# A two-layer graph network block: h tile by tile, ones counted late, weights split by ScalarE and VectorE, the last block's products in column halves

**Profiler page.** How to read it: one execution, slowest core, us unless ns; L and a number is a source line. 1 busy time by engine, 2 the same in 40 slices (tenths; PEclk the granted TensorE clock), 3 DMA queues, 4 the chain that set the end, 5 groups by cost and what they waited for, 6 DMA issues and landing times.

```text
span 85.9 us, 1629 instructions; the slowest of 8 cores (84.5 to 85.9 us)
## 1 busy us (share of the span) xinstructions
PE 71.2 (83%) x416; PEld 36.2 (42%) x416; DVE 60.2 (70%) x115; ACT 60.5 (70%) x83; POOL 44.7 (52%) x103
## 2 busy tenths in 40 slices
PE   1996599973999999999999999899999689992100
PEld 0332354421555555555555555355555234451100
DVE  3037999999797979999797979364641095588640
ACT  1520977499999999999998956999940799333300
POOL 4616475765323223569898897989950000543500
PEclk9999999999999999999999999999999999999955
DMA  0898999999999999999999700000000000003151
GB/s 0 176 248 241 318 263 283 327 311 335 354 315 351 318 309 372 326 337 332 336 325 179 98 6 0 0 0 4 4 4 8 4 0 8 0 0 122 45 211 38
DMA packets 5717, 14.83 MB, mean 173 GB/s; under 512 B 708, under 2 KB 1860, under 8 KB 5572
## 3 DMA queue, kind: packets, MB, share of 16 engines
q1 hardware_dynamic: 5556, 14.44, 55.3%
q10 hardware_dynamic: 144, 0.21, 1.0%
HBM read 13.80 MB, written 0.85 MB: 171 GB/s over the span
## 4 chain that ended last, share of the span: by engine, by line
PE 24%; DMA 24%; POOL 17%; SPq 17%; issue 6%; ACT 4%; DVE 4%; POOLq 0%; DVEq 0%; ACTq 0%
DMA w_raw<-w 24%; SPq L232 9%; SPq L236 7%; PE psum L518 5%; POOL w_lo L294 5%; PE psum L522 5%; PE psum L519 5%; PE psum L553 3%; POOL w_hi L291 3%; POOL w_raw L288 3%; PE psum L558 3%; PE psum L554 3%; POOL rstd L280 3%; ACT h_hi L354 1%; POOL nmr L283 1%
## 5 line engine op out<-in xcount | busy, mean ns | idle before, releaser
L518 PE MATMUL psum<-a_hi,h_hi 128*128 128x416 f16 x104 | 35.2, 339 | 3.7 <-ACT h_hi L354 1.9
L519 PE MATMUL psum<-a_lo,h_hi 128*128 128x416 f16 x104 | 35.2, 339 | 0.0
L522 PE MATMUL psum<-a_hi,h_lo 128*128 128x416 f16 x104 | 20.7, 339 | 0.4 <-DVE h_lo L430 0.4
L342 ACT ACTIVATE psum<-x,nmr,rstd 128x512 f32<-128x512 f32 x25 | 18.5, 770 | 2.8 <-POOL nmr L283 2.6
L397 DVE BATCH_NORM_STATS2 bn<-x 128x6 f32<-128x512 f32 x26 | 16.8, 683 | 3.7 <-DMA x<-x_own 3.5
L430 DVE TENSOR_TENSOR h_lo<-psum,h_hi 128x1024 f16<-128x1024 f32 (+1 forms) x14 | 15.5, 1110 | 4.9 <-ACT h_hi L354 4.9
L276 POOL TENSOR_SCALAR var_eps<-mv 128x2 f32<-128x2 f32 (+1 forms) x18 | 3.8, 212 | 27.5 <-DVE mv L403 14.2
L518 PEld LDWEIGHTS psum<-a_hi,h_hi 128*128 128x128 f16 x104 | 10.1, 97 | 14.4 <-issue 7.1
L410 DVE SCALAR_TENSOR_TENSOR a_lo<-adjT,a_hi 128x832 f16<-128x832 f32 (+1 forms) x15 | 13.6, 904 | 3.3 <-ACT a_hi L363 3.2
L363 ACT ACTIVATE a_hi<-adjT 128x832 f16<-128x832 f32 (+1 forms) x15 | 11.9, 794 | 3.5 <-DMA adjT<-adjT_own 3.5
L354 ACT ACTIVATE h_hi<-psum 128x1024 f16<-128x1024 f32 (+1 forms) x14 | 13.1, 933 | 1.3
(11 more groups left out here) (55 smaller groups left out, 54.4 us busy)
## 6 DMA issues: line engine op xcount, KB each, us to landing
x<-x_own SPq DMA_DIRECT2D x11, 512.0 KB, 15.5
adjT<-adjT_own SPq DMA_DIRECT2D x11, 416.0 KB, 17.8
w_raw<-w SPq DMA_DIRECT2D x1, 1024.0 KB, 20.4
x<-x_own SPq DMA_DIRECT2D x3, 256.0 KB, 5.9
out<-rows_out SPq DMA_DIRECT2D x3, 256.0 KB, 2.2
adjT<-adjT_own SPq DMA_DIRECT2D x3, 208.0 KB, 6.6
x<-x_own SPq DMA_DIRECT2D x2, 128.0 KB, 3.9
bias<-b SPq DMA_DIRECT2D x1, 256.0 KB, 20.2
```

The costliest lines, as they stand in the source:

```text
L342: nc.scalar.activation(h32[t % H_RING], x[:, t, :], ACT.Relu, bias=nmr[:, t:t + 1], scale=rstd[:, t:t + 1]).then_inc(h_made, 1)
L518: nc.tensor.matmul(g_acc[c], hi, a_hi[:, t % RING, :], start=(t == 0), stop=False)
L519: nc.tensor.matmul(g_acc[c], hi, a_lo[:, t % RING, :], start=False, stop=False)
L522: return nc.tensor.matmul(g_acc[c], h_lo[:, t % RING, c * P:(c + 1) * P], a_hi[:, t % RING, :], start=False, stop=(t == T - 1))
```

**Old kernel.**

| what | value |
|---|---|
| median of 3 timed runs | 88.25 us (86.64 to 88.27) |
| profiled execution, slowest core | span 85.9 us (the cores: 84.5 to 85.9) |
| own timing of the profiled execution | not given apart from its span |
| TensorE busy | 71.2 us, 83% of the span |
| VectorE, ScalarE, GpSimd busy | 60.2, 60.5, 44.7 us |
| ScalarE idle before the Relu of a tile (L342), for nmr | 2.6 us in all |
| counts of ones by ScalarE in the loop, two tiles each | 8 of 979 ns |
| DMA | 14.83 MB, queues near full until about 48 us |

**Reference program.**

```python
def _layernorm(x, axis=-1, eps=1e-05):
    m = jnp.mean(x, axis=axis, keepdims=True)
    v = jnp.var(x, axis=axis, keepdims=True)
    return (x - m) / jnp.sqrt(v + eps)

def reference(x, adj, L0_gnn_weight, L0_gnn_bias, ...):      # x 3327x512, adj 3327x3327, float32
    h = jnp.maximum(_layernorm(x, axis=-1), 0.0)
    x = x + adj @ (h @ L0_gnn_weight) + L0_gnn_bias
    h = jnp.maximum(_layernorm(x, axis=-1), 0.0)
    x = x + aggregator_factor @ h       # attention over the listed pairs where the mask allows them
    return x
```

**Modification.**

- h is made in steps of one tile: spread, variance, scales, h, h_hi and h_lo each for one tile. adj keeps its steps (four single ones, then pairs). x is loaded in eight single tiles and then pairs, ahead of the adj that needs it; half of the first x tile is issued by ScalarE's queue.
- GpSimd takes nmr straight from the mean (one operation with two scalars) and drops minus_mean. The first tile's h is made in SBUF by VectorE, its high part in halves by VectorE and ScalarE.
- Nine tiles are counted in the loop, one at a time, from tile 9 on; 12 tiles are counted behind g_hi and 5 behind block 0.
- The weights are loaded last. ScalarE makes w_hi in tiles 19 to 22, VectorE w_lo after its last tile. GpSimd adds the bias within the loop.
- The last two tiles' low products are ordered by chunk, and g_done follows each chunk. One small Copy stands ahead of ScalarE's wait for it.
- The last 32 rows are multiplied right behind block 0, and their joined spread in the midst of block 1. Block 2 goes in two column halves, from product to Relu, and its halves are stored from two queues. Eps now goes into the variance by three added columns of the aggregate (a block with a count of EPS * D), so GpSimd makes one power only. h2 of the blocks goes to SBUF, where it went to PSUM.

The diff, cut to its core:

```diff
+X_LOADS, X_LOAD_OF = spans([1] * 8 + [2] * 9)
+A_LOADS, A_LOAD_OF = spans([1] * 4 + [2] * 11)
+A_STEPS, A_STEP_OF = spans([1] * 4 + [2] * 11)
 LEAD = 2
-COUNTS = {4: (0, 2), 5: (2, 2), 6: (4, 2), 8: (6, 2), 9: (8, 2), 10: (10, 2), 12: (12, 2), 13: (14, 2)}
-LATE_COUNTS = [(16, 10)]
+COUNTS = {9: (0, 1), 11: (1, 1), 13: (2, 1), 15: (3, 1), 17: (4, 1), 18: (5, 1), 23: (6, 1), 24: (7, 1), 25: (8, 1)}
+LATE_COUNTS = [(9, 12), (21, 5)]
 CHUNKS = [*COUNTS.values(), *LATE_COUNTS]
+WEIGHT_STEPS = [19, 20, 21, 22]
+BIAS_STEPS = [15, 18, 21]
 RING = 8
 H_RING = 4
-WARM_UP = 16
-W_LOAD = 9
-W_STEP = 9
...
+        own["products"] = [[(slice(0, D), psum[:, C, :])], [(slice(0, D), psum[:, C + 1, :])],
+                           [(slice(0, HALF), psum[:, C + 2, 0:HALF]), (slice(HALF, D), psum[:, C + 3, 0:HALF])]]
...
         def sync_loads(sp):
-            for half in range(len(HALF_COLS)):
-                load_first_x(sp, half)
-            load_x(1)
-            load_x(2)
-            load_adj(1)
-            load_x(3)
-            load_adj(2)
-            load_x(4)
-            load_adj(3)
-            load_x(5)
-            for g in range(4, len(LOADS)):
-                load_adj(g)
-                if g + 2 < len(LOADS):
-                    load_x(g + 2)
-                if g == W_LOAD:
-                    sp.dma_start(w_raw[:], dram["w0"]).then_inc(w_in, 16)
+            load_first_x(sp, 0)
+            loaded = 1
+            for g, (t, n) in enumerate(A_LOADS):
+                while loaded < len(X_LOADS) and X_LOADS[loaded][0] <= t + n - 1 + LEAD:
+                    load_x(loaded)
+                    loaded += 1
+                if g > 0:
+                    load_adj(g)
             sp.dma_start(bias[:], dram["b0"].rearrange("(a d) -> a d", a=1).broadcast_to([P, D])
                          ).then_inc(bias_in, 16)
+            sp.dma_start(w_raw[:], dram["w0"]).then_inc(w_in, 16)
...
             pool.wait_ge(half_made, 1)
-            for s, (t, n) in enumerate(STEPS):
-                scales(pool, t, n, s, H_SCALE ** -2)
-                if 0 <= s - W_STEP < C:
-                    split_weight(s - W_STEP)
-            pool.wait_ge(bias_in, 16)
-            for b in range(LAST):
-                nc.gpsimd.tensor_tensor(x1[:, b, :], x[:, b, :], bias[:], ALU.add).then_inc(bias_added, 1)
+            for t in range(T):
+                of = slice(t, t + 1)
+                pool.wait_ge(var_done, t + 1)
+                nc.gpsimd.tensor_scalar(var_eps[:, of], mv[:, t, 1:2], EPS, H_SCALE ** -2, ALU.add, ALU.mult
+                                        ).then_inc(eps_added, 1)
+                pool.wait_ge(eps_added, t + 1)
+                nc.gpsimd.tensor_tensor(rstd[:, of], var_eps[:, of], minus_half[:], ALU.pow).then_inc(rstd_done, 1)
+                if t > 0:
+                    pool.wait_ge(rstd_done, t + 1)
+                    nc.gpsimd.tensor_scalar(nmr[:, of], mv[:, t, 0:1], rstd[:, of], -1.0, ALU.mult, ALU.mult
+                                            ).then_inc(stat_done, 1)
+                if t in BIAS_STEPS:
+                    b = BIAS_STEPS.index(t)
+                    pool.wait_ge(bias_in, 16)
+                    nc.gpsimd.tensor_tensor(x1[:, b, :], x[:, b, :], bias[:], ALU.add).then_inc(bias_added, 1)
...
+            def make_h(t):
+                act.wait_ge(stat_done, t)
+                if t >= H_RING:
+                    act.wait_ge(h_lo_made, t - H_RING + 1)
+                nc.scalar.activation(h32[t % H_RING], x[:, t, :], ACT.Relu, bias=nmr[:, t:t + 1],
+                                     scale=rstd[:, t:t + 1]).then_inc(h_made, 1)
+
+            def h_high(t):
+                ring_free(t)
+                act.wait_ge(h_made, t)
+                nc.scalar.activation(h_hi[:, t % RING, :], h32[t % H_RING], ACT.Copy).then_inc(h_hi_made, 1)
+
+            load_first_x(act, 1)
             load_adj(0, act)
             act.wait_ge(constants, 1)
             nc.scalar.activation(sign[:, 0, 0:1], ones[:], ACT.Copy)
             adj_high(0)
-            act.wait_ge(stat_done, 1)
-            nc.scalar.activation(h_hi[:, 0, :], x[:, 0, :], ACT.Relu, bias=nmr[:, 0:1],
-                                 scale=rstd[:, 0:1]).then_inc(h_hi_made, 1)
-            for s, (t, n) in enumerate(STEPS):
-                if s > 0:
-                    adj_high(s)
-                    for k in range(t, t + n):
-                        make_h(k)
-                    h_high(s)
-                if s in COUNTS:
-                    count_ones(act, COUNTS[s])
+            act.wait_ge(first_h_made, 1)
+            nc.scalar.activation(h_hi[:, 0, HALF:D], first_h[:, HALF:D], ACT.Relu).then_inc(h_hi_made, 1)
+            for t in range(1, T):
+                if A_STEPS[A_STEP_OF[t]][0] == t:
+                    adj_high(A_STEP_OF[t])
+                make_h(t)
+                h_high(t)
+                if t in COUNTS:
+                    count_ones(act, COUNTS[t])
+                if t in WEIGHT_STEPS:
+                    k = WEIGHT_STEPS.index(t)
+                    act.wait_ge(w_in, 16)
+                    nc.scalar.activation(w_hi[:, k, :], w_raw[:, k, :], ACT.Copy, scale=W_SCALE).then_inc(w_hi_made, 1)
 
         def act_rows(act):
+
+            nc.scalar.activation(first_of_rows[:], minus_limit[:], ACT.Copy)
             for c in range(C):
                 act.wait_ge(g_done, c + 1)
                 nc.scalar.activation(g_hi[:, c, :], g_acc[c], ACT.Copy,
                                      scale=G_SCALE / (ADJ_SCALE * H_SCALE)).then_inc(g_hi_made, 1)
-            for b in range(LAST):
-                if b < len(LATE_COUNTS):
-                    count_ones(act, LATE_COUNTS[b])
-                act.wait_ge(stat_done, len(STEPS) + b + 1)
-                nc.scalar.activation(h2_acc[b], x1[:, b, :], ACT.Relu, bias=nmr[:, T + b:T + b + 1],
-                                     scale=rstd[:, T + b:T + b + 1]).then_inc(h2_made, 1)
+
+            def rectified(b):
+                act.wait_ge(block_nmr[b], 1)
+                for cols, _ in products[b]:
+                    nc.scalar.activation(h2[:, b, cols], x1[:, b, cols], ACT.Relu, bias=nmr[:, T + b:T + b + 1],
+                                         scale=rstd[:, T + b:T + b + 1]).then_inc(h2_made[b], 1)
+
+            count_ones(act, LATE_COUNTS[0])
+            rectified(0)
+            count_ones(act, LATE_COUNTS[1])
+            rectified(1)
+            rectified(2)
+            store_block(act, 2, HALF_COLS[1], 2)
...
+            def h_low(t):
+                dve.wait_ge(h_hi_made, t + 1)
+                nc.vector.tensor_tensor(h_lo[:, t % RING, :], h32[t % H_RING], h_hi[:, t % RING, :], ALU.subtract
+                                        ).then_inc(h_lo_made, 1)
...
             x_spread(0)
-            x_variances(0)
+            x_variance(0)
+            x_spread(1)
+            x_variance(1)
             adj_low(0)
-            x_spread(1)
-            x_variances(1)
-            first_h()
+            dve.wait_ge(rstd_done, 1)
+            nc.vector.tensor_scalar(first_h[:], x[:, 0, :], mv[:, 0, 0:1], rstd[:, 0:1], ALU.subtract, ALU.mult
+                                    ).then_inc(first_h_made, 1)
+            dve.wait_ge(first_h_made, 1)
+            nc.vector.tensor_scalar(h_hi[:, 0, 0:HALF], first_h[:, 0:HALF], 0.0, None, ALU.max
+                                    ).then_inc(first_high_made, 1)
             x_spread(2)
-            first_h_low()
-            x_variances(2)
-            spread_steps = 1 + LEAD
-            for s in range(1, len(STEPS)):
-                ahead = range(spread_steps, max(spread_steps, min(len(STEPS), s + LEAD + 1)))
-                spread_steps = ahead.stop
-                adj_low(s)
-                for q in ahead:
-                    for t in range(STEPS[q][0], sum(STEPS[q])):
-                        x_spread(t)
-                for q in ahead:
-                    x_variances(q)
-                h_low(s)
+            x_variance(2)
+            dve.wait_ge(h_hi_made, 1)
+            dve.wait_ge(first_high_made, 1)
+            nc.vector.scalar_tensor_tensor(out=h_lo[:, 0, :], in0=first_h[:], scalar=0.0, in1=h_hi[:, 0, :],
+                                           op0=ALU.max, op1=ALU.subtract).then_inc(h_lo_made, 1)
+            for t in range(1, T):
+                if A_STEPS[A_STEP_OF[t]][0] == t:
+                    adj_low(A_STEP_OF[t])
+                if t + LEAD < T:
+                    x_spread(t + LEAD)
+                    x_variance(t + LEAD)
+                h_low(t)
...
+            def block_variance(b):
+                n = 6 * len(products[b]) + 3
+                nc.vector.bn_aggr(mv[:, T + b, :], block_spread[:, b, 0:n]).then_inc(block_var[b], 1)
+
+            def add_product(b, half=0):
+                cols, product = products[b][half]
+                dve.wait_ge(product_done[b], half + 1)
```

(214 more changed lines are left out.)

165 lines of the change are left out of this document (52 added, 113 removed).

**Predicted.** The prediction took TensorE to bound the tile loop, with a serial stretch behind it setting the end. Its terms, 0.4 + 1.5 + 1.8 - 1.3 = 2.4 us off 86.64, gave 84.2; it said 84.5 us, 8 in 10 between 83.0 and 86.8.

**Outcome.** Run time went up by 11.5%.

The changed kernel takes 97.12 us (97.06 to 98.54, 4 runs) against 87.59 us (86.64 to 88.27, 4 runs) of the kernel before, timed beside it: 1.115 times as long, 95% interval 1.107 to 1.123. The ratio leaves out the executions in which one die ran slower at a lower granted clock, so it is not the quotient of the two medians. It was forecast at 84.5 us. The profiled execution of after has a span of 96.1 us on its slowest core, 4; the kernel before had 85.9 us on core 7.

A forecast was written before the change was run, and what follows sets the result against it.

The forecast's parts named there:

- GpSimd in the loop: In the tile loop, GpSimd loses minus_mean, and ScalarE's waits for nmr, behind GpSimd's weight splits, go; within the 1.5 us.
- VectorE falling behind: Strongest way to no gain: VectorE, busy 45.52 us of the loop, gets 1.8 us more from single h_lo; about 87.5 us.
- 1.5 us back from the loop's small waits: In the tile loop, 1.5 of at most 2.4 us of TensorE's waits were to come back.
- because counts leave the loop: In the tile loop, ScalarE still fits under TensorE's 4.3 us for a pair of tiles, as counts leave.
- The prices of single parts: In the loop, for each pair, h_hi takes 2 x 597 ns against 1024, h_lo 2 x 692 against 1224.
- 1.8 us from an early g_hi: At the loop's end, low parts by chunk and an earlier table load let g_hi start while TensorE ends: 1.8 us.
- The weights' low parts behind the last tile: Behind VectorE's last tile, four operations of some 0.6 us hold every product if VectorE falls behind; about 87.5 us.
- The start: Before the loop, no minus_mean, first h without nmr, half of h_hi earlier: 0.4 us gained.
- The tail: Behind the first product, 1.3 us lost: block 1's product some 1.5 us later, last variance about 1.8 us after TensorE.

**Why the forecast was wrong.**

It was forecast that the kernel would become about 3 us faster, at 84.5 us, and it became 9.5 us slower, 97.12 us. **The main cause is one wait.** The change moved GpSimd's three bias adds from behind its last tile into the loop, at tiles 15, 18 and 21, and left the load of the bias behind all of x and adj. GpSimd stood still for 7.40 us until it landed, with the scales of tile 16 behind it in its order; ScalarE waited 7.20 us for them and TensorE 6.25 us. With the adds alone put back behind the tiles the kernel took 92.63 us, and the loop ended at 67.2 to 68.5 us again, where it had ended at 72.8 to 75.8. With the adds alone moved into the loop of the kernel before, that kernel took 101.0 us in one run, 12.9 us more. With the adds left in the loop and only the bias's load issued earlier, GpSimd did not wait, the gap was gone, and the kernel took 94.14 us. In the kernel before, core 7, the issue of the bias stands in the timeline, and its time to landing on the page:

```profile
29.55 3.37 SPq L256 DMA_DIRECT2D bias<-b  x1
```

```profile
bias<-b SPq DMA_DIRECT2D x1, 256.0 KB, 20.2
```

- **The step that failed: GpSimd in the loop.** The forecast counted what GpSimd loses (minus_mean, the weight splits) and not what it gains, the bias adds and their semaphore. The profile before had what was needed: the bias was issued at 29.55 us, behind the last adj, and took 20.2 us to land, so near 49.8 us, while TensorE needs tile 16 at about 45 us (it was done with tile 15 at 45.5 us in the changed kernel). A loop of strict order that waits for a load that late can't keep up. The risk that the forecast named, VectorE falling behind, was another one.
- **1.5 us back from the loop's small waits: none came.** Even with the bias wait gone, the loop ended where it had. The forecast let ScalarE fit under TensorE "because counts leave the loop", and put nothing down for the four w_hi that come in: in the loop of the changed kernel the counts took 7.4 us against 9.3 before, but the w_hi 2.5 us against none and h_hi 14.9 us against 13.1, and ScalarE was busy for 52.63 us in all against 49.29. With the bias adds put back behind the tiles it was busy for 7.6 to 7.7 of the 8 us near the loop's end, and TensorE waited 1.5 us for it. So the likely reading, which no run isolates, is that these parts ate what was to come back. The prices of single parts, 597 and 692 ns, were right.
- **1.8 us from an early g_hi: none came.** g_hi was to start while TensorE ends. On a core with the bias adds and w_lo both moved back it started at 68.41 us, 0.36 us behind the loop's end; before it was 0.32. The table load now stood ahead of the wait for g, but behind ScalarE's branch, and ScalarE stood still 1.45 us there; the load ended at 68.29 us. In the changed kernel itself, where TensorE came out of the gap late, g_hi began up to 0.65 us ahead of the loop's end (on six of the eight cores), and the products waited for w_lo all the same.
- **The weights' low parts behind the last tile were named as a risk and were a second cause.** The forecast put only their 2.5 us down. In front of them lay the branch to the row code, which cost VectorE 2.2 to 2.5 us on every core; that VectorE would fall behind, the reason given for the risk, was not it. With the bias adds behind the tiles, moving w_lo in front of the branch took the kernel from 92.63 to 89.28 us. A smaller loss stayed even then: with w_lo moved and the bias adds left in the loop, the first product came 1.0 to 1.6 us behind the start of g_hi, against 0.66 before, though w_lo was long done. The change also put TensorE's products behind its branch, which is the likely reason and was in no term of the forecast.
- **The start was forecast 0.4 us earlier and was later**: the first real matmul came at 10.25 us against 9.62 on the slowest cores, since the first adj tile, converted at 5.51 us before, was now there only at 7.93, and VectorE waited 2.55 us for the second x tile, whose spread the change puts ahead of adj's low part.
- **The tail came near in its sum, not in its steps**: 1.3 us longer was forecast, 1.6 was measured from the first sum to the end (15.7 us against 14.1). But the second block's sum came 2.5 us later behind the first than before (5.05 us against 2.58), where 1.5 was forecast for its product, and VectorE began the last variance 3.1 us behind TensorE's last product, not 1.8; that the sum is near is in part luck. The longer tail is most of the 2.2 us (89.28 against 87.11) by which the kernel with the adds and w_lo both moved back still loses to the kernel before.

The two causes overlap. From 1.115 of the time before, putting back the bias adds alone leads to 1.054, moving w_lo alone to 1.109, and both to 1.027; so the bias wait is worth 0.06 to 0.08 of it and w_lo behind the branch 0.03 once the bias wait is gone, and 0.006, which is not clear of the noise, while it stands. The half clock behind the gap and at the start, which added 3.4 us of busy time, cost the loop little: with TensorE kept busy by zeros in the gap, the stretch from the first bias add to the loop's end was 0.9 us shorter in the median (27.4 us against 28.3), as ScalarE and VectorE set the pace there.

**What to carry to other kernels.**

When work moves to another place in an engine's program, list its semaphores and look up in the profile when each is set: a wait in the midst of an in-order engine holds back everything behind it, needed or not, and an "idle" engine may be the one that paces the loop. A load that used to be needed last can't be used early without being issued early, and issuing it early has a price of its own on a full queue. Put work that the next stage needs first in front of a branch rather than behind it, on every engine that has a part in it, and when a large wait is taken away, expect the next ones to show.

**What the runs showed of the hardware that was not expected.**

- A branch is not free for an engine with nothing left to run. VectorE stood still 2.2 to 2.5 us on all eight cores between its last operation ahead of the branch and its first behind it, and ScalarE 1.4 to 1.8 us; with four operations of some 0.85 us in front of the branch VectorE's pause did not show. That the fetching of code is the reason was not measured. The Trainium skill says in "Runtime: NRT & Kernel Launch", section "Instruction fetch mechanics", that a taken branch to code outside the current window forces a fetch of the target page before execution goes on, and these pauses agree with it.
- The length of an idle time alone did not tell whether the clock fell. With the bias adds put back, the granted clock was about half behind idle times of TensorE of 2.70 to 2.95 us on four cores, and full behind 2.68 to 2.80 us on the other four of the same execution. In the changed kernel it was full behind 1.45 to 2.50 us on seven cores and fell behind 2.64 us on one. Where it fell, the first block's products took 1.3 to 1.7 us more, so a wait of TensorE was paid for more than once.
- Loading one row of 2 KB to 128 partitions (256 KB) cost far more than its size: in two stretches of 4 us the core's rate was 191 and 202 GB/s, against 309 and 337 in the run without this load there. That is about 1 MB less moved, an estimate from these four rates.
